# Moving four weighing tiles per window from VectorE to ScalarE in a graph attention stage

## The chip, the cores and the metric

The kernel runs on one core of a Trainium2 chip. The metric is device time in microseconds (us) of one execution; lower is better. Three runs of the kernel before gave 4051.43, 4057.52 and 4057.98 us, median 4057.52.

## The reference

A graph of 6250 nodes and 106250 directed edges (each drawn edge in both directions, and one loop per node), sorted by destination, with 128 features per node and per edge. Two graph blocks follow each other, each with a residual sum and a layer norm:

```python
x = layernorm(x + relu(appnp(x, src, dst)))          # 10 propagation steps
seg   = concat([src, dst])                           # every edge counts at both ends
raw   = (x @ w_n)[seg] + concat([e @ w_e] * 2) + b   # e: the edge features
score = leaky_relu(raw, 0.2)
ex    = exp(score - segment_max(score, seg)[seg])
att   = ex / segment_sum(ex, seg)[seg]
agg   = segment_sum(att[:, None] * concat([e, e]), seg)
x = layernorm(x + where(deg > 0, gelu(agg), x))
```

The change lies in the second block: the weighted sum of the edge rows at each node, once with the edges listed by source and once by destination.

## The kernel before

The phases run one after the other: sorting of the edges into slots, an adjacency matrix, ten propagation steps on TensorE, node scores, then `windows_phase` (line 1573), the attention stage, and the output. Where the stage can't hold all edges of a window at once, `attention_phase` would do the work instead; with these inputs it is `windows_phase`.

The nodes are cut into W = 49 windows of 128. For each window there are two lists of at most CAP = 19 tiles of 128 edges: the edges whose source lies in the window (SRC_) and those whose destination does (DST). A row of an edge has 133 fp32 numbers: 128 features, a one, the score of the edge, and its nodes. For every tile the stage makes a 128×128 matrix of weights (row = edge, column = node of the window; the weight of the edge in the column of its node, 0 elsewhere), and TensorE multiplies it into the edge rows and adds up the 38 products in PSUM (L1886).

Two engines make these matrices:

- ScalarE, `weigh` (L1821 to 1826): for the tiles t < BY_ACT, all of them by source. It scales the one-hot matrix `hot` of the tile, which VectorE had made two windows ahead (`one_hot`, L1714) for the search of the maximum, by the edges' weights.
- VectorE, `weigh` (L1750 to 1758): for the tiles from BY_ACT on, so the last source tiles and all 19 by destination. One instruction compares the column numbers with the edge's place and multiplies by the weight.

```python
BY_ACT = CAP * 4 // 5                     # 15
BY_DVE = 2 * CAP - BY_ACT                 # 23
EARLY = min(6, BY_ACT - 1)                # 6
MIDDLE_TILES = min(14, BY_DVE - 1)        # 14
```

The order on each engine is written out by hand. In one window `a`:

- VectorE (`body`, L1783): `highest_of(a)` (L1722, the maximum over the source tiles of each node), `turn(SRC_, a)` (L1729, a comparison in place that makes the transposed one-hot tiles), `table(a)` (L1736 to 1747; begins with a wait for TensorE's transpose), `weigh(a-1)`, `turn(DST, a)`, `name_places` and `one_hot` of later windows (L1704 to 1714), `score_edges(a)` (L1766 to 1775, behind both look-ups).
- ScalarE (`body`, L1840): `weigh(a-1)`, `take_sums(a-2)` (two copies out of PSUM), `score_tiles(a+1)` (19 instructions, L1817), `exponent(a)` (L1830), which waits for VectorE's `score_edges(a)`.
- TensorE (`body`, L1893): the sums of window a-1, cut into four parts, with the work of window a between them:

```python
sum_up(a.plus(-1), 0, EARLY)
eng.transpose(ps_max[:, 0:P], highest[:, :], c["ident"][:, :])   # for table(a)
sum_up(a.plus(-1), EARLY, BY_ACT)
look_up(SRC_, a)                                                 # L1873, waits for table(a)
sum_up(a.plus(-1), BY_ACT, BY_ACT + MIDDLE_TILES)
look_up(DST, a)                                                  # waits for turn(DST, a)
sum_up(a.plus(-1), BY_ACT + MIDDLE_TILES, 2 * CAP)
```

- SP issues the transfers (`body`, L1665): source rows two windows ahead, destination rows one window ahead (L1642), and the places, which go out to DRAM and come back spread over all partitions (L1647, L1654). It waits for the look-ups that free `turned`.

Semaphores count the single tiles: `by_act` and `by_dve` go up by one for each weighed tile, and TensorE waits for the one that it multiplies next. `used_act` lets ScalarE write the source tiles of the next window when TensorE has multiplied the last of its tiles, and VectorE's `weigh` waits for `multiplied`, the end of the window before. `cycles` (L1561) writes the body out for 12 windows and repeats it in a loop; what is left over is written out singly.

Of the kernel before, what the change touches and what calls it, by code (L numbers as in the profile page):

```python
# [1572 lines left out]
def windows_phase(nc, s, c, k, v):  # L1573

    ctx = ExitStack()
    with ctx:
# [5 lines left out]

        W, CAP = s.W, s.CAP
        CP = CAP + CAP % 2
        BY_ACT = CAP * 4 // 5
        BY_DVE = 2 * CAP - BY_ACT
        EARLY = min(6, BY_ACT - 1)
        MIDDLE_TILES = min(14, BY_DVE - 1)
        DST, SRC_ = 0, 1
        sums, totals = v["z01"], v["total"]  # L1590
        rows = [[sb(f"w_rows_d{b}", [P, CAP, ROW], FP32) for b in range(3)],
# [35 lines left out]
        def by_window(eng):  # L1627
            return eng.value_load(k["by_window"][0:1, 0:1], min_val=0, max_val=1) == 1
# [53 lines left out]
        def _(eng):  # L1682
            with eng.If(by_window(eng)):
# [24 lines left out]
                def one_hot(a):  # L1708
# [3 lines left out]
                    eng.wait_ge(placed[SRC_], a.j + 1)  # L1712
                    eng.wait_ge(by_act, BY_ACT * (a.j + 1))
                    eng.tensor_tensor(hot[a.ring(3)][:, :, :, :],  # L1714
# [35 lines left out]
                def weigh(a):  # L1750

                    eng.wait_ge(weighed, a.j + 1)
                    eng.wait_ge(multiplied, 4 + a.j)
                    for t in range(BY_ACT, 2 * CAP):
                        n, q = (SRC_, t) if t < CAP else (DST, t - CAP)
# [52 lines left out]
        def _(eng):  # L1808
            with eng.If(by_window(eng)):
                eng.sem_inc(by_act, 3 * BY_ACT)  # L1810
                eng.sem_inc(copied, 2)
# [9 lines left out]
                def weigh(a):  # L1821
                    eng.wait_ge(weighed, a.j + 1)
                    eng.wait_ge(used_act, a.j + 1)
                    for t in range(BY_ACT):
                        eng.activation(weights[:, t, :], hot[a.ring(3)][:, t // 2, :, t % 2], ACT.Copy,  # L1825
# [33 lines left out]
        def _(eng):  # L1859
            with eng.If(by_window(eng)):  # L1860
# [16 lines left out]
                def sum_up(a, first, end):  # L1877
                    for t in range(first, end):
                        if t == 0:
                            eng.wait_ge(copied, a.j + 1)  # L1880
                        if t < BY_ACT:
                            eng.wait_ge(by_act, BY_ACT * (a.j + 3) + t + 1)
                        else:
                            eng.wait_ge(by_dve, BY_DVE * (a.j + 4) + t - BY_ACT + 1)
                        n, q = (SRC_, t) if t < CAP else (DST, t - CAP)
                        m = eng.matmul(ps_sum[a.ring(2)][:, 0:P + 1], weights[:, t, :],  # L1886
                                       rows[n][a.ring(len(rows[n]))][:, q, 0:P + 1], start=t == 0, stop=t == 2 * CAP - 1)
                    if end == BY_ACT:
                        m.then_inc(used_act, 1)
                    if end == 2 * CAP:  # L1890
                        m.then_inc(multiplied, 1)

                def body(a, before=True, now=True):  # L1893
                    if before:
                        sum_up(a.plus(-1), 0, EARLY)
                    if now:
                        eng.wait_ge(reduced, a.j + 2)
                        eng.transpose(ps_max[:, 0:P], highest[:, :], c["ident"][:, :]).then_inc(flat, 1)
                    if before:
                        sum_up(a.plus(-1), EARLY, BY_ACT)  # L1900
                    if now:
                        look_up(SRC_, a)
                    if before:
                        sum_up(a.plus(-1), BY_ACT, BY_ACT + MIDDLE_TILES)
                    if now:
                        look_up(DST, a)
                    if before:
                        sum_up(a.plus(-1), BY_ACT + MIDDLE_TILES, 2 * CAP)
                body(At(0, 0, 0), before=False)
# [60 lines left out]
def gnn_kernel(nc, x, src, dst, edge_rows, att_w, att_b, out):  # L1970
    s = Shapes(x.shape[0], src.shape[0])
    ctx = ExitStack()
    with ctx:
        def sb(name, shape, dt):
            return ctx.enter_context(nc.sbuf_tensor(name, shape, dt))

        c, k = constants(nc, sb, s), kept(nc, sb, s)
        k["zeroed"] = ctx.enter_context(nc.semaphore("zeroed"))
        v = {"z": sb("v_z", [P, s.W, P], FP32), "z01": sb("v_z01", [P, s.W, P], FP32),
             "score": sb("v_score", [P, s.W], FP32), "best_dst": sb("v_best_dst", [P, s.W], FP32), "total": sb("v_total", [P, s.W], FP32)}  # L1980
        with ExitStack() as steps:
            def sb_steps(name, shape, dt):
                return steps.enter_context(nc.sbuf_tensor(name, shape, dt))

            of_edges(nc, sb_steps, s, k)
            spent = []
            slots_phase(nc, s, c, k, v, x, src, dst, att_w, att_b, spent)
            v["pieces"] = [sb_steps(f"v_pieces{n}", [P, s.W, 2 * P], FP16) for n in range(2)]
            with ExitStack() as building:
                for name in ("low_t", "code_t"):  # L1990
                    k[name] = building.enter_context(nc.sbuf_tensor(f"k_{name}", [P, s.FG * P], FP16))
                keys_phase(nc, s, c, k, v, spent)
                nc.clear_and_free_semaphores(spent)
                nc.all_engine_barrier()
                adjacency_phase(nc, s, c, k, v)
            appnp_phase(nc, s, c, k, v, x, edge_rows)
        nodes_phase(nc, s, c, k, v, x)
        maxima_phase(nc, s, c, k)
        attention_phase(nc, s, c, k, v)
        windows_phase(nc, s, c, k, v)  # L2000
        output_phase(nc, s, c, k, v, out)
# [22 lines left out]
```

## Time and profile before

| | |
|---|---|
| median of three runs | 4057.52 us |
| the profiled execution | 4057.05 us |
| its span in the profile | 4055.2 us |
| the attention stage in it (`windows_phase`) | from about 3160 to 3978 us |
| granted TensorE clock over the span (1.0 is 2.4 GHz) | 0.945 |
| TensorE busy over the span | 3495.3 us, 86% |
| VectorE busy over the span | 2351.1 us, 58% |
| ScalarE busy over the span | 1164.8 us, 29% |

The table is an average over phases with different limits; the ten propagation steps alone hold 2379.6 us of matmuls. For the change only the attention stage counts. In the rows PE is TensorE (PEld its weight loads), DVE VectorE, ACT ScalarE, and SPq the queue of SP's transfers. L1756 is line 1756 of the kernel. A group in the timeline is a run of equal instructions on one engine: its start, how long it lasted in all, and how many there were; brackets give the idle time of the engine before it and whose end ended that. Matmuls in fp32 appear as two records per tile.

### The profile page before, as it was taken

Reading aid. Unit: us, or ns where it says so; the run is one execution under the profiler, and the core shown is the slowest. Engines: PE = TensorE matmul, PEld = TensorE weight load, DVE = VectorE, ACT = ScalarE, POOL = GpSimd, SP = SyncE. Lnnn points to the kernel's source line nnn. Section 1 sums busy time; section 2 is a strip of 40 time slices with the busy share of each in tenths; the row PEclk is TensorE's granted clock in tenths of the full one; section 3 lists DMA queues with packets and bytes.
Section 4 is the critical chain, followed back from the end, with each engine's and each line's share of the span. In section 5 each row is a group of like instructions: output and inputs, shape, how many; then the busy total and the mean of one; then the engine's idle time right before and its main releaser. Section 6 shows DMA issues by size and latency. Waiting matters only on the chain. (4 is left out here: it accounts for less than half of the span.)

```text
span 4055.2 us, 88998 instructions
## 1 busy us (share of the span) xinstructions
PE 3495.3 (86%) x32107; PEld 3171.8 (78%) x32107; DVE 2351.1 (58%) x5307; ACT 1164.8 (29%) x3255; POOL 1177.2 (29%) x940
## 2 busy tenths in 40 slices
PE   2189997999999999999999999999992487878882
PEld 2178886888888888888788888888882487878882
DVE  8588885885334334333343443223227698989997
ACT  7388881000000000000000000000000566666661
POOL 0300000005666666666666666100300000000000
PEclk9999998999999999999999999999996788898886
DMA  3056666457778878778788888544441566666661
GB/s 109 9 213 247 247 247 261 150 163 221 236 247 275 246 241 263 233 257 255 221 258 245 257 267 258 175 154 161 151 142 32 219 250 234 236 233 240 248 237 38
DMA packets 233764, 849.36 MB, mean 209 GB/s; under 512 B 81855, under 2 KB 104435, under 8 KB 208440
## 3 DMA queue, kind: packets, MB, share of 16 engines
q1 hardware_dynamic: 156228, 727.97, 51.8%
q0 software_dynamic: 69984, 58.40, 5.4%
q10 hardware_dynamic: 7307, 59.78, 4.9%
q8 instruction: 147, 2.41, 0.3%
q14 instruction: 98, 0.80, 0.1%
HBM read 609.63 MB, written 236.42 MB: 209 GB/s over the span
## 5 line engine op out<-in xcount | busy, mean ns | idle before, releaser
L1101 PE MATMUL z_ps<-v_pieces,space 128*128 128x256 f16 x21609 | 2379.6, 274 | 58.0 <-DMA space<-adjacency 35.5
L1101 PEld LDWEIGHTS z_ps<-v_pieces,space 128*128 128x128 fp8e4 x21609 | 2122.8, 98 | 314.9 <-issue 61.1
L1017 POOL DMA_INDIRECT edge_list_src<-stage,place x850 | 1079.8, 1270 | 824.1 <-issue 824.1
L1157 DVE SCALAR_TENSOR_TENSOR v_z<-z_ps,k_keep,z_part 128x128 f32 (+1 forms) x441 | 154.7, 351 | 1197.4 <-ACT z_part L1122 1194.8
L1122 ACT ACTIVATE z_part<-z_ps,k_keep 128x128 f32<-128x128 f32 x441 | 158.9, 367 | 2284.8 <-PE z_ps L1101 1792.2
L732 ACT ACTIVATE a_matrix<-a_ps 128x784 fp8e4<-128x784 f32 x392 | 323.0, 825 | 66.1 <-PE a_ps L692 40.4
L703 PE MATMUL a_psz<-v_pieces,a_matrix 128*128 128x256 f16 x2401 | 324.1, 272 | 9.2 <-issue 7.5
L1886 PE MATMUL w_ps_sum<-w_rows_s,w_weights 128*128 128x129 f32 x1862 | 275.2, 303 | 23.1 <-ACT w_weights L1825 23.0
L1817 ACT ACTIVATE w_scores<-w_hot,w_lifted 128x128 f32<-128x128 bf16 x931 | 284.9, 522 | 11.6 <-DVE w_hot L1714 6.0
L1886 PE MATMUL w_ps_sum<-w_rows_d,w_weights 128*128 128x129 f32 x1862 | 283.2, 318 | 0.0
L1886 PEld LDWEIGHTS w_ps_sum<-w_rows_s,w_weights 128*128 128x128 f32 x1862 | 260.1, 209 | 27.2 <-ACT w_weights L1825 26.8
L1886 PEld LDWEIGHTS w_ps_sum<-w_rows_d,w_weights 128*128 128x128 f32 x1862 | 270.3, 232 | 0.0
L703 PEld LDWEIGHTS a_psz<-v_pieces,a_matrix 128*128 128x128 fp8e4 x2401 | 226.2, 97 | 38.8 <-issue 19.4
L1756 DVE TENSOR_SCALAR w_weights<-c_row,w_place_d,w_weight 128x128 f32<-128x128 f32 x931 | 243.1, 346 | 0.0
L1825 ACT ACTIVATE w_weights<-w_hot,w_weight 128x128 f32<-128x128 bf16 x735 | 220.1, 388 | 7.7 <-issue 6.2
L692 PE MATMUL a_ps<-a_hot_col,a_hot_low 128*128 128x196 f16 x1568 | 202.0, 250 | 11.4 <-DVE a_hot_col L632 10.5
L632 DVE TENSOR_TENSOR a_hot_col<-a_cols,k_code_t 128x3136 f16<-128x3136 f16 x98 | 174.9, 1785 | 0.0
L692 PEld LDWEIGHTS a_ps<-a_hot_col,a_hot_low 128*128 128x128 f16 x1568 | 146.1, 98 | 22.1 <-DVE a_hot_col L632 11.2
L1164 DVE TENSOR_TENSOR v_pieces<-v_z,v_pieces (+1 forms) x441 | 129.6, 294 | 56.4 <-DVE v_pieces L1162 0.4
L1160 DVE TENSOR_TENSOR v_z<-v_z (+1 forms) x441 | 129.3, 293 | 48.6
L1873 PE MATMUL w_ps_pair<-w_pieces,w_turned_d 128*128 128x6 bf16 x931 | 63.3, 201 | 107.3 <-DVE w_turned_d L1729 107.3
L1873 PEld LDWEIGHTS w_ps_pair<-w_pieces,w_turned_d 128*128 128x128 bf16 x931 | 60.5, 164 | 115.1 <-issue 115.1
(291 smaller groups left out, 2220.1 us busy)
## 6 DMA issues: line engine op xcount, KB each, us to landing
space<-adjacency SPq DMA_DIRECT2D x441, 784.0 KB, 9.0
edge_list_src<-zeros SPq DMA_DIRECT2D x49, 1263.5 KB, 6.0
w_rows_s<-edge_list_src SPq DMA_DIRECT2D x49, 1263.5 KB, 7.4
w_rows_d<-edge_list_dst SPq DMA_DIRECT2D x49, 1263.5 KB, 9.5
edge_list_dst<-stage ACTq DMA_DIRECT2D x36, 1163.8 KB
stage<-in_edge_attr_dram SPq DMA_DIRECT2D x36, 1120.0 KB
adjacency<-a_matrix SPq DMA_DIRECT2D x49, 784.0 KB
w_turned_s<-places_src SPq DMA_DIRECT2D x49, 640.0 KB, 6.5
```

Source lines behind the costliest of these rows:

```text
L632: eng.tensor_tensor(hot_col[:, i, :, :, :, :].rearrange("p a w f i -> p a (w f) i"), cols2[:, :, :].unsqueeze(1).broadcast_to([P, PAIRS, F ...
L692: m = eng.matmul(out[:, :, e * FINE:(e + 1) * FINE], hot_low[:, i, a + bank, :, e], hot_col[:, i, a + bank, :, :, e], start=True, stop=True)
L703: m = eng.matmul(ps_step[r % 2], matrix[r % 3][:, w, :], pieces[0][:, w, :], start=w == 0, stop=w == W - 1)
L732: eng.activation(matrix[b][:, :, 4 * FINE * u:4 * FINE * (u + 1)] .rearrange("p w (k f) -> p k w f", f=2 * FINE), psum[(r * UNITS + u) % R ...
L1017: eng.indirect_dma_start(k["list"][1], bass.IndirectOffsetOnAxis(ap=place[b][:, e:e + 1], axis=0), stage[b][:, e, :], None).then_inc(scatt ...
L1101: m = eng.matmul(out, matrix[b][:, w, :], pieces[par][:, w, :], start=w == 0, stop=w == W - 1)
L1122: eng.activation(part[b][:, :], psum[b][:, P:2 * P], ACT.Copy, scale=k["keep"][:, bass.ds(j, 1)]).then_inc(scaled, 1)
L1157: eng.scalar_tensor_tensor(now, psum[b][:, 0:P], k["keep"][:, bass.ds(j, 1)], part[b][:, :], ALU.mult, ALU.add).then_inc(added[b], 1)
L1756: eng.tensor_scalar(weights[:, t, :], c["row"][:, :], place[n][a.ring(len(place[n]))][:, q:q + 1], weight[a.ring(2)][:, t:t + 1], ALU.is_e ...
L1817: m = eng.activation(scores[:, :, t], hot[a.ring(3)][:, t // 2, :, t % 2], ACT.Copy, scale=lifted[a.ring(2)][:, t:t + 1])
L1825: eng.activation(weights[:, t, :], hot[a.ring(3)][:, t // 2, :, t % 2], ACT.Copy, scale=weight[a.ring(2)][:, t:t + 1]).then_inc(by_act, 1)
L1886: m = eng.matmul(ps_sum[a.ring(2)][:, 0:P + 1], weights[:, t, :], rows[n][a.ring(len(rows[n]))][:, q, 0:P + 1], start=t == 0, stop=t == 2 ...
```

## The change

BY_ACT becomes CAP. ScalarE then weighs all 19 source tiles of a window, VectorE only the 19 destination tiles (BY_DVE falls from 23 to 19). TensorE's order follows from the same numbers: 13 instead of 9 source tiles stand between the transpose and the first look-up. MIDDLE_TILES falls from 14 to 11: before, four source and ten destination tiles stood between the look-ups, and nine behind the second; afterwards it is eleven and eight. EARLY stays 6.

```diff
         W, CAP = s.W, s.CAP
         CP = CAP + CAP % 2
-        BY_ACT = CAP * 4 // 5
+        BY_ACT = CAP
         BY_DVE = 2 * CAP - BY_ACT
         EARLY = min(6, BY_ACT - 1)
-        MIDDLE_TILES = min(14, BY_DVE - 1)
+        MIDDLE_TILES = min(11, BY_DVE - 1)
```

## Rows read from the trace of the kernel before

**Rows 1.** windows table: us; busy us (instructions) of PE, PEld, DVE, ACT, POOL; PEclk, DMA, GB/s

```profile
3190.00:3384.00 194.00, 162.15 (x1380) 156.07 (x1380) 181.16 (x564) 128.97 (x448) 0.00 (x0) 0.89 0.65 244
```

**Rows 2.** waits, 3150 to 3990 us: who waited for whom, us in all, times, longest

```profile
ACT w_weight L1830 <- DVE w_score L1775: 269.4, 49, 10.1
...
PE w_ps_pair L1873 <- DVE w_turned_d L1729: 107.3, 49, 2.6
...
DVE w_best L1736 <- PE w_ps_max L1898: 16.5, 12, 3.8
```

**Rows 3.** timeline of one window: start us, us, engine, line, operation, count, [idle before]

```profile
3435.90 2.68 DVE L1722 TENSOR_REDUCE w_highest<-w_scores 128x128 f32<-128x2432 f32 x1
...
3436.29 4.50 ACT L1825 ACTIVATE w_weights<-w_hot,w_weight 128x128 f32<-128x128 bf16 x15
...
3437.96 0.33 SPq L1642 DMA_DIRECT2D w_rows_d<-edge_list_dst  x1
...
3438.80 2.53 PE L1886 MATMUL w_ps_sum<-w_rows_s,w_weights 128*128 128x129 f32 x18
...
3440.89 5.82 ACT L1817 ACTIVATE w_scores<-w_hot,w_lifted 128x128 f32<-128x128 bf16 x19
...
3441.53 1.12 DVE L1756 TENSOR_SCALAR w_weights<-c_row,w_place_s,w_weight 128x128 f32<-128x128 f32 x4
...
3441.66 1.31 PE L1873 MATMUL w_ps_pair<-w_pieces,w_turned_s 128*128 128x6 bf16 x19 [0.33 <-DVE w_pieces L1747]
3442.56 4.95 DVE L1756 TENSOR_SCALAR w_weights<-c_row,w_place_d,w_weight 128x128 f32<-128x128 f32 x19
...
3443.81 2.40 PE L1886 MATMUL w_ps_sum<-w_rows_d,w_weights 128*128 128x129 f32 x20
3447.43 0.88 DVE L1729 TENSOR_SCALAR w_turned_d<-w_turned_d,c_col 128x2560 bf16<-128x2560 bf16 x1
...
3448.46 1.30 PE L1873 MATMUL w_ps_pair<-w_pieces,w_turned_d 128*128 128x6 bf16 x19 [2.25 <-DVE w_turned_d L1729]
...
3450.21 0.23 DVE L1704 TENSOR_SCALAR w_place_d<-w_rows_d,k_first_node 128x19 f32<-128x19 f32 x1
...
3451.87 2.68 DVE L1722 TENSOR_REDUCE w_highest<-w_scores 128x128 f32<-128x2432 f32 x1
```

**Rows 4.** line 1756 on its own, source tiles: count, ns min/median/max, first and last start

```profile
L1756 DVE TENSOR_SCALAR w_weights<-c_row,w_place_s,w_weight x196: 337/344/352, 3195.4 to 3969.3; 128x128 f32<-128x128 f32 x196
```

**Rows 5.** timeline, the same VectorE line twice among the last windows

```profile
3813.06 2.68 DVE L1722 TENSOR_REDUCE w_highest<-w_scores 128x128 f32<-128x2432 f32 x1
...
3828.53 2.68 DVE L1722 TENSOR_REDUCE w_highest<-w_scores 128x128 f32<-128x2432 f32 x1
```

**Rows 6.** timeline, the last window of the stage

```profile
3968.09 4.49 ACT L1825 ACTIVATE w_weights<-w_hot,w_weight 128x128 f32<-128x128 bf16 x15
...
3968.64 5.38 PE L1886 MATMUL w_ps_sum<-w_rows_s,w_weights 128*128 128x129 f32 x38 [0.18 <-ACT w_weights L1825]
```

**Rows 7.** timeline, two of the long waits of VectorE at L1736

```profile
3407.45 0.29 DVE L1736 TENSOR_REDUCE w_best<-w_ps_max 128x1 f32<-128x128 f32 x1 [3.43 <-PE w_ps_max L1898]
...
3785.50 0.29 DVE L1736 TENSOR_REDUCE w_best<-w_ps_max 128x1 f32<-128x128 f32 x1 [2.34 <-PE w_ps_max L1898]
```

**Rows 8.** windows table, 2 us stretches of the same window, columns as in rows 1

```profile
3436.00:3438.00 2.00, 1.25 (x9) 1.25 (x9) 2.00 (x1) 1.94 (x7) 0.00 (x0) 1.00 0.39 102
...
3446.00:3448.00 2.00, 0.20 (x2) 0.01 (x1) 2.00 (x7) 0.70 (x3) 0.00 (x0) 1.00 0.79 327
...
3450.00:3452.00 2.00, 2.00 (x11) 2.00 (x11) 1.83 (x10) 0.00 (x1) 0.00 (x0) 0.50 0.05 3
```

**Rows 9.** transfers issued in that window: count, KB each, us to landing

```profile
w_rows_d<-edge_list_dst SPq DMA_DIRECT2D x1, 1263.5 KB, 10.2
```

**Rows 10.** landing of w_rows_d over 46 windows

```profile
DMA to landing us min/median/max: 7.5/9.5/11.2
```

**Rows 11.** timeline, TensorE in the first window of the stage, before its clock has risen

```profile
3193.11 3.72 PE L1886 MATMUL w_ps_sum<-w_rows_s,w_weights 128*128 128x129 f32 x18
```

## The prediction

> **What bounds the kernel now.** The change touches only the attention stage, from about 3160 to 3978 us of a span of 4055.2 us. So I read the table of stretches first, to see which engine has no room there. In a stretch of 194 us VectorE is busy for 181.2, TensorE for 162.2 and ScalarE for 129.0 [rows 1]: VectorE at 93% is the likely bound, ScalarE has a third of its time free.
>
> A busy share alone does not say who waits for whom, so the waits came next [rows 2]. ScalarE waits 49 times, once per window, 269.4 us in all (5.5 us each), for the scores that VectorE finishes last. TensorE waits 49 times, 107.3 us in all, for VectorE's `turn` of the destination places (L1729). VectorE waits for another engine only 12 times, 16.5 us in all: at L1736, for the transposed maxima. Everybody waits for VectorE, and VectorE for nearly nobody.
>
> The timeline of one window shows it in order [rows 3]. I count from the start of L1722 (3435.90) to its next start (3451.87): 15.97 us. The reader should see VectorE's rows joined end to end, and TensorE standing for 2.25 us in front of its second look-up (L1873, 3448.46), which begins as soon as L1729 has ended.
>
> **The change part by part.** *VectorE loses four tiles per window.* The four source tiles start at 3441.53 and the destination tiles behind them at 3442.56 [rows 3]: 1.03 us, or 0.26 per tile. (The row says 1.12 because the last tile overlaps what follows.) All 196 such instructions go, four in each of 49 windows, at a median of 344 ns when taken singly and with overlap counted twice [rows 4]; I use the 1.03 and not 4 × 0.344. They lie on the path, since VectorE has nothing else to wait for behind them: L1729, the naming of places, the one-hot comparison and the scores all start 1.03 us earlier. The last 12 or so windows have a shorter cycle (15.47 us [rows 5]), but lose the same four tiles.
>
> The last window gains nothing: there the source sums run from 3968.64 for 5.38 us while ScalarE's 15 tiles end at 3972.58, 19 tiles would end at 3973.8, and TensorE has still the 19 destination tiles to do [rows 6]. So 48 windows × 1.03 = **49.4 us**.
>
> *ScalarE gains four tiles.* Fifteen take 4.50 us [rows 3], 0.30 each, so the weighing ends 1.2 us later, at 6.09 us of the window instead of 4.89. Behind it on ScalarE stand the two copies of the sums and the score tiles of the next window (L1817), which start at 4.99 and take 5.82: they would end at 12.0. VectorE's next L1722 needs them at 15.97 − 1.03 = 14.94, so 2.9 us of cover are left, and I cost this at nothing. Without the cover it would be 1.2 us per window. `one_hot` waits for all of ScalarE's tiles of the window before; they end at 6.09, and it runs at about 12.
>
> The Trainium skill speaks against this exchange: "ScalarE: Activation LUTs", section "Rules for kernel authors", gives multiplications to VectorE and not to ScalarE. The rows agree for the single tile (0.30 against 0.26). By the rule the kernel would lose 0.04 us on each of 192 tiles, 8 us, instead of gaining 49; that is rival 5 below.
>
> *TensorE has its look-ups in another place of its order.* The source sums in front of the first look-up now take 13 tiles instead of 9 behind the early six. They ended 0.54 us behind ScalarE's last tile (3438.80 + 2.53 against 3436.29 + 4.50), so they will end at 6.09 + 0.54 = 6.63, where the look-up began at 5.76 (3441.66): it is 0.87 late and ends at 7.94. Eleven destination tiles follow; ten took 2.40, so 2.64: 10.58. The second look-up needs L1729, which allows it at 12.56 − 1.03 = 11.53. TensorE is there 0.95 us before that, and this cost is nothing too. What would be late without the cover is the second look-up, and behind it VectorE's scores. The tiles left over are eight instead of nine. The six early tiles and the transpose stay where they were, and so does VectorE's wait at L1736.
>
> *The waits at L1736.* Of the 16.5 us, three long ones sit where the written-out loop of an engine turns: 3.43 and 2.34 us [rows 7] and the longest, 3.8 by the waits view. They come from ScalarE and VectorE standing still there and stay. The other nine have 16.5 − 9.5 = **7.0 us** together. They follow TensorE at half speed: in the window read, the granted clock is 1.00 while TensorE idles before the second look-up and 0.50 (1.2 GHz) a few us behind it, and the leftover sums are late [rows 8]. After the change that idle time is 0.95 us and not 2.25. A pause of about that size exists already at the window's start (TensorE busy for 1.25 of 2.00 us, clock 1.00), and the clock doesn't fall behind it. Bounds: 0 if the clock falls as often as now, 7.0 if it doesn't fall; nothing here shows a loss, but see rival 4. I take 7.0, because 0.95 is nearer to the pause without a fall.
>
> *SP's queue and the transfers.* SP's order is unchanged, but its transfers must land within a shorter window. The tightest is the destination rows: issued at 2.06 us of the window (3437.96), landed 10.2 later [rows 9], at 12.26; VectorE needs them at L1704, 14.31 − 1.03 = 13.28. The slack is 1.0 us; at the slowest landing of 46, 11.2 [rows 10], it is 0.0, and in the last windows, which are 0.5 us shorter, less. Bounds: 0, or 0.5 us in each of 12 windows, 6 us. I take 0, by the median of 9.5.
>
> Sum: 4057.05 (profiled execution, span 4055.2) − 49.4 − 7.0 = 4000.6. The median of the runs is 0.5 above that execution, so **4001 us**.
>
> **Rivals.** *2. The clock falls as often as now.* Then the 7.0 us stay: 4008 us. For it: TensorE still pauses twice in a window.
>
> *3. A transfer takes part of it back.* The four large transfers of a window now come closer together; the DMA share is 0.79 still 10 to 12 us into the window [rows 8]. If the destination rows land 0.5 us beyond the slowest of now in every window, 48 × 0.5 = 24 us come back: 4025 us. It would have to be 1.0 us beyond it, 12.2, for the gain to vanish: 4050 us or more. Against it: the source look-up ends later, so the transfer that SP issues behind it leaves the destination rows alone for 0.9 us longer.
>
> *4. Slower: the chain ScalarE, source sums, look-up, eleven tiles, look-up becomes the bound.* It has 0.95 us of slack, and only at the fast clock. At half speed 18 source matmuls take 3.72 us [rows 11], 0.207 each. The 26 then take 5.4 from 2.90 on, the look-up 1.31, 22 destination matmuls 4.55: the second look-up begins at 14.1 and not at 12.56, and the window is 1.6 us longer than now. In all 48 windows that is +75 us: 4132 us. It decides where more than 1.03 / (1.03 + 1.6) = 40% of the windows have the slow clock in this stretch. Against it: the clock was 1.00 there, and the change gives TensorE less idle time.
>
> *5. ScalarE's dearer tile counts in full*, as by the rule above: 4065 us. It wants a ScalarE without cover; it waits 5.5 us per window.
>
> **How the numbers follow.** Forecast 67%, rival 2 12%, rival 3 13% (of which 3% with the gain gone), rival 4 6%, rival 5 2%. A difference under 0.2%, about 8 us, can't be told from none. Faster by more than that: 67 + 12 + 10 + part of the rest, 0.90; within it 0.05; slower 0.05 (part of rival 4 is weak). The range goes down to 3993, as the tiles may each be worth a little more where the slow clock also cost time outside the waits, and up to 4025, rival 3.
>
> **What would show it.** Right: L1722 comes every 14.4 to 14.9 us; L1756 has 931 instructions, all destination; TensorE's idle time in front of the second look-up falls from 107 us to about 45; L1736 waits three times, not twelve; ScalarE's wait for the scores falls from 5.5 us to about 3.3. Wrong: VectorE idle in front of L1704 with a DMA as the releaser (rival 3), or in front of L1766 or L1736 with TensorE at 0.50 (rivals 2 and 4), or in front of L1722 for ScalarE (rival 5).

## The result, and the profile after

The changed kernel takes 4000.85 us (median of four runs, 3999.4 to 4001.97), the kernel before 4057.69: a ratio of 0.9859, 95% interval 0.9847 to 0.9871. The forecast was 4001 us. The profiled execution took 3999.40 us with a span of 3997.6, against 4057.05 and 4055.2 before. One window first, from the timeline of the kernel after (start us, us, engine, line, operation, count, idle before); it answers to [rows 3].

```profile
3403.78 2.68 DVE L1722 TENSOR_REDUCE w_highest<-w_scores 128x128 f32<-128x2432 f32 x1
...
3404.17 5.66 ACT L1825 ACTIVATE w_weights<-w_hot,w_weight 128x128 f32<-128x128 bf16 x19
...
3405.84 0.33 SPq L1642 DMA_DIRECT2D w_rows_d<-edge_list_dst  x1
...
3406.98 3.40 PE L1886 MATMUL w_ps_sum<-w_rows_s,w_weights 128*128 128x129 f32 x26
...
3409.20 4.97 DVE L1756 TENSOR_SCALAR w_weights<-c_row,w_place_d,w_weight 128x128 f32<-128x128 f32 x19
...
3409.93 5.82 ACT L1817 ACTIVATE w_scores<-w_hot,w_lifted 128x128 f32<-128x128 bf16 x19
...
3410.21 1.26 PE L1873 MATMUL w_ps_pair<-w_pieces,w_turned_s 128*128 128x6 bf16 x19
...
3411.33 2.70 PE L1886 MATMUL w_ps_sum<-w_rows_d,w_weights 128*128 128x129 f32 x22
...
3414.08 0.88 DVE L1729 TENSOR_SCALAR w_turned_d<-w_turned_d,c_col 128x2560 bf16<-128x2560 bf16 x1
...
3415.11 1.28 PE L1873 MATMUL w_ps_pair<-w_pieces,w_turned_d 128*128 128x6 bf16 x19 [1.07 <-DVE w_turned_d L1729]
...
3416.78 0.23 DVE L1704 TENSOR_SCALAR w_place_d<-w_rows_d,k_first_node 128x19 f32<-128x19 f32 x1
...
3418.44 2.68 DVE L1722 TENSOR_REDUCE w_highest<-w_scores 128x128 f32<-128x2432 f32 x1
```

The window lasts 14.66 us. ScalarE's 19 tiles end 6.05 us into it (3404.17 + 5.66 − 3403.78) and TensorE's source sums at 6.60; the second look-up starts at 11.33, after a pause of 1.07 us. Behind that pause the clock falls, as the table of stretches of the same kernel shows (the granted clock is the third number from the end):

```profile
3415.00:3416.00 1.00, 0.89 (x15) 0.92 (x16) 0.97 (x4) 0.75 (x3) 0.00 (x0) 1.00 0.58 240
...
3417.00:3418.00 1.00, 1.00 (x7) 1.00 (x6) 0.90 (x6) 0.00 (x0) 0.00 (x0) 0.50 0.02 5
```

Next the waits of the stage, from the waits view of the kernel after (us in all, times, longest), which answer to [rows 2].

```profile
ACT w_weight L1830 <- DVE w_score L1775: 158.0, 49, 7.9
...
PE w_ps_pair L1873 <- DVE w_turned_d L1729: 50.9, 48, 1.7
...
DVE w_best L1736 <- PE w_ps_max L1898: 10.2, 8, 3.2
...
DVE w_place_d L1704 <- DMA w_rows_d<-edge_list_dst: 6.5, 4, 4.7
```

ScalarE's wait falls from 5.5 to 3.2 us per window and TensorE's from 107.3 to 50.9 us in all. VectorE's wait at L1736 falls from 16.5 us in 12 to 10.2 in 8; L1704 has 0.7 us of new waits inside the stage (the rest is the first two windows, as before). VectorE remains the engine without room, as the table of stretches shows against [rows 1]:

```profile
3190.00:3384.00 194.00, 167.55 (x1481) 162.29 (x1480) 179.52 (x551) 151.94 (x527) 0.00 (x0) 0.93 0.71 263
```

The granted clock has risen from 0.89 to 0.93 in this stretch. From the start of L1722 in the first full window (3189.42 before, 3188.55 after) to the last one (3952.68 and 3895.47) the kernel before takes 763.26 us and the changed one 706.92: 56.3 of the 57.6 us lie there.

### The profile page after: what moved, and what is told of

Same layout as the page of the kernel before. It is cut to its first block and busy times, and to the rows that moved or that the text cites. A ratio compares the mean times of both kernels' runs of the same rounds, so it can differ in the third digit from the quotient of the medians.

```text
span 3997.6 us, 88206 instructions
## 1 busy us (share of the span) xinstructions
PE 3474.5 (87%) x32107; PEld 3154.7 (79%) x32107; DVE 2295.1 (57%) x5111; ACT 1221.8 (31%) x3451; POOL 1183.5 (30%) x940
## 5 line engine op out<-in xcount | busy, mean ns | idle before, releaser
L1886 PEld LDWEIGHTS w_ps_sum<-w_rows_s,w_weights 128*128 128x128 f32 x1862 | 267.0, 207 | 50.9 <-issue 40.4
L1817 ACT ACTIVATE w_scores<-w_hot,w_lifted 128x128 f32<-128x128 bf16 x931 | 285.0, 521 | 10.2 <-DVE w_hot L1714 5.9
L1825 ACT ACTIVATE w_weights<-w_hot,w_weight 128x128 f32<-128x128 bf16 x931 | 277.4, 387 | 7.0 <-issue 5.4
L1886 PE MATMUL w_ps_sum<-w_rows_d,w_weights 128*128 128x129 f32 x1862 | 260.8, 301 | 0.0
L1886 PEld LDWEIGHTS w_ps_sum<-w_rows_d,w_weights 128*128 128x128 f32 x1862 | 245.9, 213 | 0.0
L1164 DVE TENSOR_TENSOR v_pieces<-v_z,v_pieces (+1 forms) x441 | 129.3, 293 | 56.4 <-DVE v_pieces L1162 0.4
L629 DVE TENSOR_TENSOR a_hot_low<-a_rows,k_low_t 128x2048 f16<-128x2048 f16 x98 | 120.1, 1226 | 52.3 <-PE a_ps L692 50.0
L1162 DVE CAST v_pieces<-v_z (+1 forms) x441 | 113.2, 257 | 56.3 <-DVE v_z L1160 2.0
```

Source lines behind the costliest of these rows:

```text
L1817: m = eng.activation(scores[:, :, t], hot[a.ring(3)][:, t // 2, :, t % 2], ACT.Copy, scale=lifted[a.ring(2)][:, t:t + 1])
```

## The experiments

The kernels were timed in three batches on two chips (runs 1 to 4, 5 to 8 and 9 to 12), each beside runs of the kernel before, whose medians there were 4057.5, 4060.8 and 4058.5 us. I therefore compare ratios to it; 0.001 is 4.1 us. The usual window is the commonest distance from one start of L1722 to the next.

**1. Half the dose.**

```diff
-        BY_ACT = CAP
+        BY_ACT = CAP - 2
-        MIDDLE_TILES = min(11, BY_DVE - 1)
+        MIDDLE_TILES = min(13, BY_DVE - 1)
```

> Half the dose: ScalarE weighs 17 of the 19 source tiles, VectorE 21 tiles, 13 tiles between the look-ups. If VectorE's time sets the window, two tiles are worth 2 x 0.26 us in 48 windows, 24.7 us, and some of the short waits at L1736 go: 4029 to 4033 us, L1722 every 15.2 us or so. If a chain over ScalarE and TensorE decided, the gain would not halve: near 4001 or near 4057.

4024.4 us, ratio 0.9918 (0.9902 to 0.9935): 33 us less than before, and 24 more than the changed kernel. The usual window is 15.24 us, between 15.76 and 14.65. So VectorE's tiles pay by the piece. The time is 5 us under the expected range: the first two tiles brought some 9 us more than the last two. The waits view has most of them: L1736 has 9.5 us in 7 waits already, where the kernel before has 16.5 in 12.

**2. VectorE's work put back, all else as changed.** `spare` is a new tile.

```diff
+                    for t in range(CAP - 4, CAP):
+                        eng.tensor_scalar(spare[:, t - CAP + 4, :], c["row"][:, :],
+                                          place[SRC_][a.ring(4)][:, t:t + 1],
+                                          weight[a.ring(2)][:, t:t + 1], ALU.is_equal, ALU.mult)
                     for t in range(BY_ACT, 2 * CAP):
```

> The changed kernel, but VectorE still makes four source tiles, into a spare tile that nobody reads, in front of its 19. ScalarE's 19 tiles and TensorE's new order stay. If VectorE's time is the gain: back by 49 us, 4050 us, or 4057 if the waits at L1736 come back with TensorE's longer pause. If the order on TensorE or the count of its waits were the gain: 4001.

4053.8 us, ratio 0.9988 (0.9979 to 0.9997). The gain is gone but for some 5 us, with ScalarE's 19 tiles and the new order in place. The usual window is 15.67 us, 1.01 more than with the change, where the prediction had priced the four instructions at 1.03. This is the decisive run: the time of four VectorE instructions is most of the gain (48 × 1.01 = 48.5 us), and the waits come back with it, TensorE's for L1729 and VectorE's at L1736 (waits view of this kernel; its lines stand 1 or 5 further down):

```profile
PE w_ps_pair L1878 <- DVE w_turned_d L1730: 101.2, 49, 2.4
...
DVE w_best L1737 <- PE w_ps_max L1903: 15.5, 14, 3.5
```

**3. ScalarE's longer time alone**, in the kernel before:

```diff
                     for t in range(BY_ACT):
+                        if t == BY_ACT - 1:
+                            for i in range(4):
+                                eng.activation(spare[:, i, :], hot[a.ring(3)][:, i // 2, :, i % 2], ACT.Copy,
+                                               scale=weight[a.ring(2)][:, i:i + 1])
                         eng.activation(weights[:, t, :], ...
```

> The kernel before with four more ScalarE instructions of the weighing's kind, into a spare tile, in front of its last tile, so that ScalarE has the changed kernel's 19 and VectorE keeps its 23. If ScalarE's cover holds, 4057 us (4053 to 4061), its wait for the scores falling from 5.5 to 4.3 us per window. If ScalarE's added time counts in full: 1.2 x 48 = 58 us more, 4115.

4051.1 us, ratio 0.9984 (0.9975 to 0.9993): not slower, and rather a little faster than expected. The cover holds; ScalarE's wait for the scores is 206.9 us in 49, 4.2 per window. The gain of some 6 us is in the waits at L1736 again (waits view of this kernel; lines as in run 2):

```profile
PE w_ps_pair L1878 <- DVE w_turned_d L1730: 46.3, 32, 2.3
...
DVE w_best L1737 <- PE w_ps_max L1903: 9.1, 5, 4.0
```

The late last source tile delays TensorE's middle part, its pause in front of the second look-up shrinks, and of the nine short waits at L1736 three are left, though VectorE does all of its old work. That the first brings about the last is argued and not shown: TensorE also has new, short waits for ScalarE's last tile.

**4. Only the place of TensorE's pause**, in the kernel before:

```diff
-        MIDDLE_TILES = min(14, BY_DVE - 1)
+        MIDDLE_TILES = min(18, BY_DVE - 1)
```

> The kernel before with MIDDLE_TILES 18 in place of 14: four more tiles stand in front of the second look-up, five and not nine behind it. VectorE has the same work. If TensorE's pause of 2.25 us in front of the second look-up is what makes its clock fall and VectorE wait at L1736, the pause falls to about 1.2 us, the nine short waits become few, and the time 4050 to 4053. If the clock falls for another reason, the waits stay and the time is 4057.

4076.3 us, ratio 1.0044 (1.0031 to 1.0058): the other way. The pause did shrink (43.7 us in 47), but a second one opened behind the last sums, before ScalarE's first tile of the next window. Timeline of this kernel:

```profile
3444.20 1.29 PE L1873 MATMUL w_ps_pair<-w_pieces,w_turned_d 128*128 128x6 bf16 x19 [1.36 <-DVE w_turned_d L1729]
...
3448.45 2.95 PE L1886 MATMUL w_ps_sum<-w_rows_s,w_weights 128*128 128x129 f32 x12 [1.27 <-ACT w_weights L1825]
...
3451.65 0.29 DVE L1736 TENSOR_REDUCE w_best<-w_ps_max 128x1 f32<-128x128 f32 x1 [0.57 <-PE w_ps_max L1898]
```

And the table of stretches around it, columns as above:

```profile
3444.00:3445.00 1.00, 0.81 (x14) 0.83 (x15) 0.97 (x5) 0.00 (x0) 0.00 (x0) 1.00 0.00 0
...
3446.00:3447.00 1.00, 1.00 (x7) 0.88 (x5) 0.93 (x6) 0.00 (x0) 0.00 (x0) 0.54 0.00 0
...
3450.00:3451.00 1.00, 1.00 (x7) 1.00 (x7) 1.00 (x2) 1.00 (x5) 0.00 (x0) 0.50 0.77 271
```

The reader should see that the clock falls behind the first pause (1.36 us) and is still at 0.50 behind the second (1.27 us), so that the slow stretch now covers the early six tiles: twelve matmuls take 2.95 us, the transpose is late, and VectorE waits at L1736 in 46 windows (31.7 us in all). The usual window is 16.41 us instead of 15.76.

**5 to 7. The same knob in the changed kernel**, where it stands at 11: 14, 18 and 8.

```diff
-        MIDDLE_TILES = min(11, BY_DVE - 1)
+        MIDDLE_TILES = min(14, BY_DVE - 1)
```

> The changed kernel with MIDDLE_TILES left at 14: ScalarE and VectorE as changed, fourteen destination tiles between the look-ups and five behind. By the sum on record the second look-up is possible at 7.94 + 3.4 = 11.3 us, still in front of L1729's 11.5, so it would cost nothing: 4001 us. If, as in the fourth experiment, the place of TensorE's pause decides, the pause moves behind the last sums and the slow clock falls on the early six tiles and the transpose: a wait of 0.6 us at L1736 in nearly all windows, 4025 to 4030 us.

> The changed kernel with MIDDLE_TILES 18: one destination tile behind the second look-up. Eighteen tiles take 4.4 us, so the look-up is possible at 12.4 us and not 11.5: 0.8 us beyond the slack that the prediction gave this chain. If the slack was sized right, VectorE waits for the look-ups (L1766) and the time is 4040 us, or up to 4070 if the slow clock falls on the early six as well. If the chain has more room: 4001 to 4030.

> The changed kernel with MIDDLE_TILES 8: eleven tiles behind the second look-up. TensorE's pause in front of the look-up grows from 1.0 to 1.7 us, and there is none behind the last sums. If a pause at that place is harmless unless the leftover sums run into the next window: 4001 to 4008 us, with short waits at L1736 as in the kernel before. If any longer pause costs: 4020 or more.

| MIDDLE_TILES | ratio (95%) | L1736: us, waits |
|---|---|---|
| 8 | 0.9888 (0.9872 to 0.9905) | 19.6, 28 |
| 11, as changed, the result and run 9 | 0.9859 and 0.9851 | 10.2, 8 and 11.1, 7 |
| 14 | 0.9897 (0.9881 to 0.9913) | 22.6, 28 |
| 18 | 0.9938 (0.9921 to 0.9954) | 29.9, 33 |

None of the three is as good as 11, though the two ratios for 11 come from other batches than the rest. Run 5 also parts the change in two: BY_ACT alone brings 42 of the 57 us, MIDDLE_TILES 11 the rest. With 14 the early six are slow in about half of the windows and not in nearly all, so the loss is 17 us and not the 24 to 29 expected. Two neighbouring windows of that kernel, in its timeline, show both cases: twelve matmuls in 2.92 us and a wait of 0.64, then twelve in 1.86 and none.

```profile
3439.61 2.92 PE L1886 MATMUL w_ps_sum<-w_rows_s,w_weights 128*128 128x129 f32 x12 [1.74 <-ACT w_weights L1825]
...
3442.78 0.29 DVE L1736 TENSOR_REDUCE w_best<-w_ps_max 128x1 f32<-128x128 f32 x1 [0.64 <-PE w_ps_max L1898]
...
3454.98 1.86 PE L1886 MATMUL w_ps_sum<-w_rows_s,w_weights 128*128 128x129 f32 x12 [1.24 <-ACT w_weights L1825]
...
3457.43 0.28 DVE L1736 TENSOR_REDUCE w_best<-w_ps_max 128x1 f32<-128x128 f32 x1
```

With 18 the time came out near the expected 4040 (4037.8), but by another way. The second look-up is late, yet VectorE waits for the look-ups only a little (waits view of that kernel):

```profile
DVE w_best L1736 <- PE w_ps_max L1898: 29.9, 33, 6.2
...
DVE w_edge_pair L1766 <- PE w_ps_pair L1873: 12.9, 21, 2.0
```

I had expected 0.8 us in all 48 windows at L1766, 38 us, and found 12.9 us, 2.6 of which the kernel before has too. VectorE needs the look-up's result only at L1766. Of the 34 us lost, 20 are longer waits at L1736: 15 in short ones, the slow early six again, and 5 at the turns of the loops. With 8 the leftover sums run into the next window and the early six start late, so the same wait comes from the other side: 0.0033 more than the change, 13 us, and not the 0 to 8 expected.

**9 to 11. The early six, directly.** Run 9 is the changed kernel again, for the comparison on one chip. In runs 10 and 11 two tiles are moved behind the transpose, in the kernel before and in that of run 5.

```diff
-        EARLY = min(6, BY_ACT - 1)
+        EARLY = min(4, BY_ACT - 1)
```

> The changed kernel itself, on the chip of the three runs sent with it, to compare them with. 0.986 of the kernel before.

> The kernel before with EARLY 4 in place of 6: two source tiles fewer stand in front of the transpose. If the nine short waits at L1736 are the six early tiles at half speed (six take 2.5 us and end behind the transpose's due time, four take 1.7 us), they vanish and the time is 4050 us, 0.998 of the kernel before. If the waits come from leftover sums of the window before, half of them stay: 4053 us. If the waits have nothing to do with it: 4057.

> The fifth experiment (changed kernel, MIDDLE_TILES 14) with EARLY 4. If all that MIDDLE_TILES 14 cost was the slow clock on the early six tiles in front of the transpose, its waits at L1736 (22.6 us) shrink to those of the loop's turns and the time comes back to the changed kernel's, 0.986 of the kernel before. If it costs through the second look-up as well: 0.989 stays.

Run 9: 3998.6 us, ratio 0.9851 (0.9836 to 0.9866). Run 10: 4050.3 us, 0.9981 (0.9972 to 0.9990). Run 11: 4001.1 us, 0.9860 (0.9845 to 0.9875). Run 11 came as the early tiles at half speed foretold. Run 10 did so in its time, but its waits did not vanish. The waits at L1736, first run 10, then run 11:

```profile
DVE w_best L1736 <- PE w_ps_max L1898: 7.8, 10, 2.7
```

```profile
DVE w_best L1736 <- PE w_ps_max L1898: 7.7, 2, 5.0
```

In run 10 two waits at the turns of a loop (2.71 and 2.56 us) make 5.3 us of the 7.8, where the kernel before has three with 9.5. Eight short waits are left, but with 2.5 us instead of 7.0. The clock is no better there: 0.87 over 3200 to 3700 us, 0.88 in the kernel before. So it is not the slow clock as such that costs, but slow matmuls in front of the transpose. Run 11 gets back what MIDDLE_TILES 14 had cost, 0.9897 to 0.9860 (in different batches), and all of its short waits.

Why the short waits of run 10 only shrink can be read in the kernel before. Its timeline of the window that follows the one of [rows 3] has one of them:

```profile
3449.62 4.22 PE L1886 MATMUL w_ps_sum<-w_rows_d,w_weights 128*128 128x129 f32 x18
...
3453.63 2.51 PE L1886 MATMUL w_ps_sum<-w_rows_s,w_weights 128*128 128x129 f32 x12
...
3456.29 0.29 DVE L1736 TENSOR_REDUCE w_best<-w_ps_max 128x1 f32<-128x128 f32 x1 [0.94 <-PE w_ps_max L1898]
```

The leftover sums at half speed run on into this window, so the early six start 1.76 us into it and not at 0.85, and they are slow themselves. In the kernel before all short waits but the first window's stand in such windows, with the early six starting at 1.74 us or later. In nearly all windows with a short wait of runs 4 and 5 the early six start in time, at 0.84 to 0.94 us, and all six are slow. So there are two ways to the same wait. Run 10 can't part them, because four tiles are through sooner in either case; in its windows with short waits the early tiles still start at 1.7 us or later.

**8 and 12. The next step: GpSimd takes destination tiles.** Three, and then four with EARLY 4. GpSimd makes the last tiles of the window with VectorE's instruction; TensorE waits for them by a semaphore of their own.

```diff
+        BY_POOL = 3
-        BY_DVE = 2 * CAP - BY_ACT
+        BY_DVE = 2 * CAP - BY_ACT - BY_POOL
...
+        @block.gpsimd
...
+                    eng.wait_ge(weighed, a.j + 1)
+                    eng.wait_ge(multiplied, 4 + a.j)
+                    eng.sem_inc(begun, 1)
+                    for t in range(2 * CAP - BY_POOL, 2 * CAP):
+                        eng.tensor_scalar(weights[:, t, :], c["row"][:, :],
+                                          place[DST][a.ring(2)][:, t - CAP:t - CAP + 1],
+                                          weight[a.ring(2)][:, t:t + 1], ALU.is_equal, ALU.mult).then_inc(by_pool, 1)
```

> The changed kernel, with the last three destination tiles of a window made by GpSimd, which is idle in this stage; VectorE makes 16. If VectorE's time still sets the window and nothing else is near: 3 x 0.26 x 48 = 37 us less, 3964 us. By the slack of 1.0 us (0 at the slowest landing) that the prediction gave the destination rows, part of it turns into waits at L1704: 3970 to 3985. If GpSimd's tiles are late for TensorE's last sums, or slow VectorE down: 4001 or more.

> GpSimd takes four destination tiles, and EARLY is 4. VectorE's window falls by another 0.26 us to about 13.7 us, which is where the destination rows were sized to be late: 12 us less than with three tiles if they land in time (0.974 of the kernel before), about the same as with three tiles (0.977) if the waits at L1704 grow by what VectorE saves.

Run 8: 3967.2 us, ratio 0.9767 (0.9751 to 0.9784), the best of the study and 0.009, some 35 us, under the changed kernel. Run 12: 3968.7 us, 0.9784 (0.9769 to 0.9799), no better. The timeline of run 8 (the lines shown stand 4 or 20 further down; L1870 is GpSimd's) shows GpSimd's three tiles early in the window and VectorE's sixteen:

```profile
3424.82 2.98 POOL L1870 TENSOR_SCALAR w_weights<-c_row,w_place_d,w_weight 128x128 f32<-128x128 f32 x3 [11.01 <-ACT w_weight L1834]
...
3429.58 4.20 DVE L1760 TENSOR_SCALAR w_weights<-c_row,w_place_d,w_weight 128x128 f32<-128x128 f32 x16
...
3434.72 1.29 PE L1893 MATMUL w_ps_pair<-w_pieces,w_turned_d 128*128 128x6 bf16 x19 [0.28 <-DVE w_turned_d L1733]
```

The usual window is 13.96 us. What stands behind it is the transfer that the prediction had found tightest: waits for the destination rows at L1704, first run 8, then run 12 (5.2 and 5.3 us of it belong to the stage's start):

```profile
DVE w_place_d L1708 <- DMA w_rows_d<-edge_list_dst: 9.9, 11, 4.2
```

```profile
DVE w_place_d L1708 <- DMA w_rows_d<-edge_list_dst: 13.5, 21, 4.3
```

In run 12 the fourth tile's 0.26 us per window, 12 us, is not seen in the time, though its windows without a wait last 13.69 us against 13.95 in run 8. It goes into waits of VectorE: those at L1704 grow by 3.6 us, and in the same view one for GpSimd's tiles at that line grows from 1.6 to 4.3, those at L1736 from 7.5 to 9.7 and those for the look-ups at L1766 from 2.6 to 5.5. Together that is 11.4 us.

## Why the prediction was right

**VectorE's four tiles: right, and shown.** 1.03 us per window were forecast; the windows at the end, written out singly, fall from 15.47 to 14.44 us, and run 2 takes 1.01 us per window back by putting the instructions back. In the looped windows the fall is 1.11 (15.76 to 14.65). The 0.1 more, 3 to 4 us in all, is not the four tiles, for run 2 keeps it (15.67). Most of it lies between the starts of L1711 and L1714: 0.22 us in the kernel before (3448.58 and 3448.80), 0.15 in the kernel after (3415.23 and 3415.38), 0.14 in run 2; why was not tried.

**ScalarE's cover: right, and shown.** The tiles end at 6.05 us (forecast 6.09), the wait per window is 3.2 us (3.3). Run 3 adds the same time without the relief and loses nothing. Rival 5 falls with it: a tile is dearer on ScalarE, 0.30 us against 0.26, and the kernel is 57 us faster, because VectorE's time sets the window (run 2). That rival went by the rule of the Trainium skill ("ScalarE: Activation LUTs", section "Rules for kernel authors") that multiplications belong on VectorE; the trace agrees for the single tile only.

**TensorE's order: the forecast times were right, the slack was too small.** The source sums end at 6.60 us (6.63), and the wait before the second look-up is 50.9 us (45). But the prediction let the chain decide when the look-up starts late, 0.95 us of slack. VectorE asks for the result only at L1766, as the timeline of the kernel before shows in the window of [rows 3], 0.80 us behind the end of the look-up (3448.46 + 1.30):

```profile
3450.56 0.39 DVE L1766 TENSOR_REDUCE w_edge_pair<-w_ps_pair 128x76 f32<-128x228 f32 x1
```

Run 6, with small waits at this line, bears it out. So rival 4 was priced too dear.

**The waits at L1736: the amount was nearly right, in part by luck; the reason half right.** 7.0 us were forecast; 6.3 came (16.5 to 10.2). Only 4.5 of them are the short waits (7.0 to 2.5); the rest are shorter waits at the loops' turns (9.5 to 7.6), which the prediction had kept. There are eight waits and not the three named as the sign. That slow matmuls late in front of the transpose make the short waits is shown by run 11 and borne out by run 10, and that the leftover sums are late was read rightly. The step that failed is "0.95 is nearer to the pause without a fall". The window of the kernel after has the clock fall behind a pause of 1.07 us, run 4 behind one of 1.36; after the change the mean granted clock is only somewhat higher (0.92 over 3200 to 3700 us against 0.88). What decides is where the slow stretch lies: behind the window shown the early six still start at 1.17 us, and no wait follows. The change put MIDDLE_TILES at 11, and runs 5 to 7 show that with 8, 14 or 18 it would have lost 13, 17 or 34 us of its gain (the ratios above against 0.9855, the mean of the two for 11). The prediction had costed that half of the change at nothing for a reason that would have passed 14 as well; that 11 is better was not foreseen.

**The transfers: right.** 0.7 us of waits at L1704, in bounds of 0 to 6. Rival 3 did not come, but its waits grow in runs 8 and 12, whose windows are 0.7 to 1.0 us shorter.

The sum of 56.4 us stands against 57.65 between the two profiled executions (57.6 in span); 0.9 of the difference lies in front of the first full window, where the change does nothing.

## What to carry to other kernels

Find the engine whose rows join end to end and for which the others wait; an instruction taken off it pays its start-to-start distance (0.26 us here, not the 0.34 of its own duration), even if it is dearer where it goes, as long as that engine has more time to spare per round than what it takes on (ScalarE waited 5.5 us and took on 1.2). When work leaves the bounding engine, look at where the others' pauses move: the pause and the slow clock behind it cost next to nothing where nobody waits for the matmuls that they delay (run 11), and 17 to 18 us where the slow clock falls on the few matmuls that the bounding engine waits for (runs 4 and 5). And keep that waited-for piece short: moving two tiles behind the transpose was worth 8 us to the kernel before without any work saved.

## What the runs showed of the hardware

TensorE's granted clock fell from 2.4 to 1.2 GHz behind a pause of 1.07 us (kernel after, the window shown) and behind one of 1.36 us (run 4). I had taken a pause of 0.95 us for too short. It does not fall behind every such pause: in the kernel after, the look-up that starts at 3444.51 follows a pause of 1.06 us, and the granted clock is 1.00 in each microsecond from 3444 to 3448. GpSimd makes three of the 128×128 fp32 tiles in 2.98 us, some 0.99 each (its spans in the profile are rough), where VectorE makes 16 in 4.20 us, 0.26 each as in [rows 3]. VectorE's 16 start at 3429.58, when GpSimd is through; what VectorE does meanwhile, the maximum at L1722, takes its usual 2.68 us beside it.
